# Two recurrent scans: which instruction carries their second wait, and where in a joint step the next block's inputs are projected

## What was changed

Two things. (1) VectorE: ahead of the GRU's scan stood a wait for `g_kept` (its own product (1-z) times h), in the first step of a block one for `g_added` (GpSimd), and the one for `cand` (the tanh). The first two now stand ahead of the transpose that turns H, behind that transpose's own wait for `h_ps`. In the same way the waits for `l_leaked` and `x_ring_in` go from the leaky scan to the transpose that turns L, behind its wait for `l_ps`. Each scan is left with one wait, for ScalarE. (2) TensorE: in joint steps the projection's 4 calls go from the end of the step to between Z and H. In steps of one recurrence alone they stay where they were.

```diff
+            def project_next(i, s, p):
+                g, q = s // KC, s % KC
+                if g in gates:
+                    if s == 0:
+                        pe.wait_ge(xp_g_in, i * 2 + p + 2)
+                    if s == L * KC:
+                        pe.wait_ge(xp_l_in, i * 2 + p + 2)
+                    if q == 0:
+                        pe.wait_ge(const_in[g], i * 2 + p + 2)
+                    project(pe, bank[g][1 - p], w_in[g], inputs(g, 1 - p), q)
...
+                    if with_l and with_g:
+                        project_next(i, s, p)
                     if with_g:
                         pe.wait_ge(rh_ready, st + 1)
                         matvec(pe, bank[H][p], k.ug[:, H], rh[:, :, 0:B * (s + 1)]).then_inc(h_ps, 1)
...
-                    g, q = s // KC, s % KC
-                    if g in gates:
...
-                        project(pe, bank[g][1 - p], w_in[g], inputs(g, 1 - p), q)
+                    if not (with_l and with_g):
+                        project_next(i, s, p)
...
                         dve.wait_ge(h_ps, st + 1)
-                        dve.transpose(th[:], bank[H][p][:, 0:P]).then_inc(pre_h, 1)
+                        dve.wait_ge(g_kept, st + 1)
                         if s == 0:
                             dve.wait_ge(g_added, i * 2 + p + 1)
-                        dve.wait_ge(g_kept, st + 1)
+                        dve.transpose(th[:], bank[H][p][:, 0:P]).then_inc(pre_h, 1)
                         dve.wait_ge(cand, st + 1)
                         dve.tensor_tensor_scan(pairs_at(k.h_gru, u + 1), times_g[:], add_g[:], 0.0, ALU.mult, ALU.add).then_inc(g_h, 1)
                     if with_l:
                         dve.wait_ge(l_ps, st + 1)
-                        dve.transpose(tl[:], bank[L][p][:, 0:P]).then_inc(l_pre, 1)
+                        dve.wait_ge(l_leaked, st + 1)
                         if s == 0:
                             dve.wait_ge(x_ring_in, i * 2 + p + 2)
-                        dve.wait_ge(l_leaked, st + 1)
+                        dve.transpose(tl[:], bank[L][p][:, 0:P]).then_inc(l_pre, 1)
                         dve.wait_ge(l_gate, st + 1)
                         dve.tensor_tensor_scan(up[:], x_ring[:, p, 2 * S * s:2 * S * s + 2 * S], add_l[:], 0.0, ALU.mult, ALU.add).then_inc(l_summed, 1)
```

## The computation

```python
# layer 0, the leaky cell
gate  = sigmoid(h @ Wh.T + z_t @ Wz.T + b)
h_new = tanh(h * (1 - alpha) + gate * z_t)
# layer 2, the GRU
z  = sigmoid(xzt + h @ U_z + vz)
r  = sigmoid(xrt + h @ U_r + vr)
hh = tanh(xht + r * h @ U + vh)
h_new = (1.0 - z) * h + z * hh
# all of it
x = x + leaky(x);  x = x + experts(x);  x = x + gru(x);  x = x + adapted(x)
```

## Baseline

| | before |
|---|---|
| median of 3 runs | 11134.19 us |
| profiled execution, its own time | 11139.48 us |
| its span in the trace | 11137.6 us |
| TensorE (PE) busy | 10292.5 us, 92% |
| VectorE (DVE) busy | 4723.7 us, 42% |
| ScalarE (ACT) busy | 2403.8 us, 22% |
| turn R, Z, H, L on VectorE (L706, L710, L720, L728) | about 648 us each, 2048 times |
| sigmoid or tanh on ScalarE (L594, L596, L603, L606, L611) | 209 to 217 ns each, 2048 times |
| the two scans (L725, L733) | 191 ns each, 2048 times |
| mean granted TensorE clock | 0.986 |

### One profiled run, no edit

One profiled execution on the slowest core, in us unless ns is written; L12 is line 12 of the kernel. 1 busy time (PEld: TensorE's weight loads), 2 busy tenths in 40 slices (PEclk: granted clock), 3 DMA queues, 4 the chain that ended last, 5 costly groups with the idle time before them and its releaser, 6 DMA issues. The chain is left out here.

```text
span 11137.6 us, 611378 instructions
## 1 busy us (share of the span) xinstructions
PE 10292.5 (92%) x285193; PEld 8186.0 (73%) x285199; DVE 4723.7 (42%) x19229; ACT 2403.8 (22%) x10971; POOL 312.1 (3%) x739
## 2 busy tenths in 40 slices
PE   6777789999999889999999889999999889999999
PEld 4444448888888558888888468888888457777776
DVE  3333225555555335555555235555555233333333
ACT  1111102222222112222222112222222011111111
POOL 0000000000000000000000000000000000000000
PEclk9999999999999999999999999999999999999999
DMA  2000350000000440000000520000000610000000
GB/s 86 32 25 32 120 210 5 5 5 5 5 5 5 163 160 5 5 5 5 5 5 5 213 110 5 5 5 5 5 5 29 239 64 6 6 6 8 6 6 13
DMA packets 67492, 453.32 MB, mean 41 GB/s; under 512 B 8834, under 2 KB 8834, under 8 KB 39779
## 3 DMA queue, kind: packets, MB, share of 16 engines
q1 hardware_dynamic: 50658, 381.17, 8.7%
q10 hardware_dynamic: 9216, 16.78, 0.4%
q0 software_dynamic: 5120, 16.78, 0.4%
HBM read 364.30 MB, written 50.40 MB: 37 GB/s over the span
## 5 line engine op out<-in xcount | busy, mean ns | idle before, releaser
L119 PE MATMUL bank<-weights,h_gru 128*2 128x128 f32 x131072 | 4025.2, 274 | 154.2 <-DVE h_gru L725 153.5
L119 PEld LDWEIGHTS bank<-weights,h_gru 128*2 128x2 f32 x131072 | 3458.2, 111 | 567.4 <-DVE h_gru L725 543.4
L119 PE MATMUL bank<-weights,h_leaky 128*2 128x128 f32 (+1 forms) x65536 | 2175.1, 273 | 267.7 <-ACT h_leaky L611 267.6
L119 PE MATMUL bank<-weights,rh_run 128*2 128x128 f32 (+1 forms) x65536 | 2192.1, 274 | 31.1 <-DVE rh_run L708 11.1
L119 PEld LDWEIGHTS bank<-weights,h_leaky 128*2 128x2 f32 (+1 forms) x65536 | 1755.8, 97 | 561.3 <-ACT h_leaky L611 554.1
L119 PEld LDWEIGHTS bank<-weights,rh_run 128*2 128x2 f32 (+1 forms) x65536 | 1611.0, 97 | 576.7 <-DVE rh_run L708 568.5
L706 DVE STREAM_TRANSPOSE r_t_run<-bank 128x128 f32<-128x128 f32 x2048 | 648.4, 317 | 1163.7 <-PE bank L119 1162.6
L720 DVE STREAM_TRANSPOSE h_t_run<-bank 128x128 f32<-128x128 f32 x2048 | 648.3, 317 | 624.9 <-PE bank L119 622.1
L728 DVE STREAM_TRANSPOSE l_t_run<-bank 128x128 f32<-128x128 f32 x2048 | 648.0, 316 | 529.2 <-PE bank L119 508.2
L606 ACT ACTIVATE l_gate_and_h_run<-l_t_run 128x8 f32<-128x8 f32 x2048 | 443.9, 217 | 1798.4 <-DVE l_t_run L728 1798.4
L603 ACT ACTIVATE cand_and_keep_run<-h_t_run 128x8 f32<-128x8 f32 x2048 | 443.4, 216 | 1685.6 <-DVE h_t_run L720 1685.6
(11 more groups left out here) (159 smaller groups left out, 4127.2 us busy)
## 6 DMA issues: line engine op xcount, KB each, us to landing
weights<-in_w_key SPq DMA_DIRECT2D x64, 2048.0 KB, 8.5
weights<-in_w_value SPq DMA_DIRECT2D x64, 2048.0 KB, 13.2
ada_w_run<-in_w SPq DMA_DIRECT2D x16, 1024.0 KB
xin_run<-expert_in SPq DMA_DIRECT2D x64, 256.0 KB, 13.2
expert_out<-yo_run ACTq DMA_DIRECT2D x64, 256.0 KB, 10.4
weights<-in_wg SPq DMA_DIRECT2D x12, 1024.0 KB, 14.7
weights<-in_ug SPq DMA_DIRECT2D x12, 1024.0 KB, 22.0
acts<-in_x SPq DMA_DIRECT2D x8, 1024.0 KB, 20.0
```

What stands on the lines that cost most here:

```text
L119: last = pe.matmul(bank[32 * j:32 * j + m, 0:P], states[:, q, :], w[:, q, j * P:(j + 1) * P], start=False, stop=(q == KC - 1), tile_positi ...
```

## Forecast, written ahead of the run

Every step was taken as bound by a latency chain (product, transpose, sigmoid or tanh, VectorE, next product). Saving 102 us at the scans less 15 us for the projection, -87 us, gave 11047 us, range 10975 to 11135.

## On the chip

Change in run time: -1.4%.

The kernel after takes 10974.11 us (median; 10970.51 to 10975.6), before it was 11133.6 us on the same chip (medians of four runs): a ratio of 0.9857, 95% interval 0.9842 to 0.9871, so 159.5 us or 1.43% faster. The profiled execution has a span of 10973.7 us against 11137.6 us. A faster kernel was forecast, with a gain of 87 us (11047 us).

A forecast was written before the change was run, and what follows sets the result against it.

The forecast's parts named there:

- 0.04 us for one wait: Before each scan on VectorE: one wait less saves 0.04 us, over 2560 scans 102 us.
- a start of the scan's own: Before the scans on VectorE: 0.07 us of extra idle time is the second wait or the scan's own start.
- the 15 us charged for the projection: TensorE, joint steps: the projection nearly fits the hole between Z and H; 0.01 us x 1536 = 15 us charged.
- That the transposes pay nothing: VectorE's transposes: the early wait moved there, behind the late one, costs nothing.
- the rival that the prediction named: Transposes pay what the scans save, and the projection delays H 0.03 us in 1536 steps: 11180 us; slower had 0.11.
- 2560 scans on the chain: One scan per GRU step or leaky-only step counts, 512 + 1536 + 512 = 2560; a joint step's leaky scan doesn't.

The follow-up runs named there:

- The move alone: The kernel before with the projection moved between Z and H in joint steps, all VectorE waits as before: 11158.14 us, ratio 1.0015.
- the waits alone: The kernel after with the projection put back at the end of the joint step, only the scans' waits changed: 10978.06 us, ratio 0.9852.

## Review

### Why the direction was right and the size wrong

**The cause.** The kernel got faster by 159.5 us (1.43%) because of the order in which VectorE asks for two semaphores ahead of one instruction. Before the change each scan (the VectorE instruction that makes the new state) asked first for VectorE's own product, long done, and last for ScalarE's tanh or sigmoid, which comes last; it then started 0.0725 us later than with one wait (idle time 0.354 against 0.282 us). With only the order of the scans' waits turned, late one first, and nothing else changed, the kernel took 0.9851 of the time before; with the waits moved to the transposes and TensorE's order left alone 0.9852; with the full change 0.9857. The three intervals overlap almost wholly. Turning the order on the transposes of the changed kernel, early one first, brought 0.072 us back on average in each of 2560 steps and the kernel to 1.0022 of the time before.

**The step that failed: 0.04 us for one wait.** The prediction took the wait that a scan loses to be worth 0.04 us, 102 us over 2560 steps; it measured 0.0725 us. The prediction had the right row, 0.07 us between an operation with one wait and the scans, and put a part of it down to a start of the scan's own, because a third wait, in the first step of a block, added only 0.03 us. The scan has no such start: with one wait it idles 0.282 us, which is the 0.275 us before another VectorE operation with one wait (r times h) and 0.007 us for a longer tanh. The second wait costs 0.0725 us, the third 0.03 us; the price of the third says nothing of that of the second. 2560 x 0.0725 = 186 us, less the 15 us charged for the projection, is 171 us and a time of 10963 us, 11 us from what was measured. The 0.04 us itself was a value chosen between 0.03 and 0.07 us, without a row for it.

**That the transposes pay nothing** for the waits moved to them was right, and the argument for it too: in the trace before, a tanh of ScalarE that asked for the late semaphore first and an early one second started as soon as one with a single wait. The transpose of L in the stretch of the leaky cell alone idles 0.976 us before and 0.975 us after. With the waits of the transposes turned the whole gain was gone (1.0022 of the time before), so the rival that the prediction named (the transposes pay what the scans save) was one swapped pair of lines away.

**The projection between Z and H** (the next block's input products, moved up on TensorE) was read as nearly fitting TensorE's idle time there, and 0.01 us per joint step, 15 us, was charged as a margin. The move alone made the kernel 16 us slower (ratio 1.0015), 13 us of it in the joint stretches: H starts 1.98 instead of 1.95 us after R. It made no gain by itself, since R, ahead of which TensorE was freed, waits for VectorE's scan (900.7 of the 911.8 us that its weight loads idle). Together with the waits the move costs nothing: the joint stretches take 6088.6 us with it and 6093.6 us with the waits alone. In its old place the projection then ends just when the earlier scan lets R go (in one step with the waits alone at 3002.93 + 0.22 = 3003.15 against 3003.10 + 0.06 = 3003.16 us), so TensorE has no more idle time to lose there; this reading rests on the timeline, and a kernel with a longer projection, which would show it, was not run.

**2560 scans on the chain** held: 0.073 us came off each step of the leaky cell alone, 0.068 us off the GRU alone, 0.062 us off a joint step. In a joint step about 0.01 us of the 0.0725 us is lost, with the projection in either place.

**Why the order counts** is in the trace too, which holds a record of each semaphore instruction (EVENT_SEMAPHORE, on VectorE's queue, DVEq; count, then shortest, median and longest in ns, first and last start). First a GRU step before the change and its record, which is that of the line that waits for the tanh; then, with the scans' waits turned, those of the lines that wait for VectorE's own product and, in the first step of a block, for GpSimd:

```profile
3001.32 0.22 ACT L603 ACTIVATE cand_and_keep_run<-h_t_run 128x8 f32<-128x8 f32 x1 [0.85 <-DVE h_t_run L720]
...
3001.64 0.19 DVE L725 TENSOR_TENSOR_SCAN h_gru<-zero_and_z_run,cand_and_keep_run 128x16 f32<-128x16 f32 x1 [0.35 <-ACT cand_and_keep_run L603]
```

```profile
L724 DVEq EVENT_SEMAPHORE  x2048: 21/21/50, 1637.0 to 11066.6; - x187
```

```profile
L722 DVEq EVENT_SEMAPHORE  x1920: 21/21/21, 1604.5 to 10906.3; - x192
L724 DVEq EVENT_SEMAPHORE  x128: 49/50/50, 1600.6 to 10847.0; - x128
```

### What to carry to other kernels

Where an instruction on a latency chain waits for two semaphores, look at the idle time before it beside that of a neighbour with one wait, and at which of its waits has a semaphore record of its own; here 0.07 us of difference was worth 1.4%, since it came back in 2560 steps. Either give the instruction only the wait that ends last and put the early ones on one that has time, or turn the order; in this program the late one has to be asked for first, and moving a wait helps only if it stands in that order at its new place. Filling a hole on an engine that others wait for, as the projection between Z and H did, gained nothing here (16 us lost by itself), since the chain ran elsewhere.

### What the runs showed of the hardware

- On VectorE a second wait costs about 0.07 us if the late semaphore is asked for last (0.0725 us before a scan after ScalarE, 0.075 us before a transpose after TensorE), and nothing if it is asked for first (the scan idles 0.282 us with one wait or two, 0.28 us with three).
- A third wait in the bad order adds 0.03 us to either (0.38 against 0.35 us before a scan, 0.42 against 0.39 us before a transpose).
